# A cross-attention, sparse gated FFN and routed mixture kernel: the gate product in passes with other slots for its counts, the mixture of tiles 0 to 5 inside the last down group, one clearing of semaphores

## The edit

The gate product runs in 16 passes over 15 weight loads: the first chunk is used for tiles 0 to 3 and then at once for tiles 4 to 7, then come the other 7 chunks for tiles 0 to 3, then for tiles 4 to 7. The loads of the magnitudes and of s start after pass 8 and are spread out, and each of ScalarE's counts gets a slot of its own from a table. The up and down weights' buffers are placed elsewhere. The last down group weights, turns, mixes and adds all of tiles 0 to 5; routing and mixing stand between a step's two tiles, the last two steps take tile 6 first, and the batches of the choice of experts are (0,1,2), (3,4,5), (6), (7). The LayerNorms' semaphores belong to the section's own list, which is cleared once.

```diff
-    def __init__(self, nc, ctx, name):
-        sem = places(nc, ctx, name)[2]
+    def __init__(self, nc, ctx, name, sem=None):
+        sem = sem or places(nc, ctx, name)[2]
         self.stats = ctx.enter_context(nc.sbuf_tensor(name + "_stats", [P, 2, 6], F32))
         self.mv = ctx.enter_context(nc.sbuf_tensor(name + "_mv", [P, 2], F32))
         self.sd = ctx.enter_context(nc.sbuf_tensor(name + "_sd", [P, 1], F32))
         self.rs = ctx.enter_context(nc.sbuf_tensor(name + "_rs", [P, 1], F32))
-        self.steps_done = sem("steps_done")
-        self.var_ready = sem("var_ready")
-        self.sd_ready = sem("sd_ready")
+        self.steps_done = sem(name + "_steps_done")
+        self.var_ready = sem(name + "_var_ready")
+        self.sd_ready = sem(name + "_sd_ready")
...
-        ln1 = LayerNorm(nc, ctx, "fast_ln1")
-        ln2 = LayerNorm(nc, ctx, "fast_ln2")
+        ln1 = LayerNorm(nc, ctx, "fast_ln1", sem)
+        ln2 = LayerNorm(nc, ctx, "fast_ln2", sem)
         ROUNDS = 7
         START, SLOPE, WINDOW = 0.755, 5.3e-4, 4
         AIM = float(KEEP_OUT + WINDOW - 1)
         PAIRS = TILES // 2
         HT = TILES // 2
-        CHUNKS = 2 * NCH
-        SLOTS_G = CHUNKS * HT
+        PASSES = 2 * NCH
+        LOADS = PASSES - 1
+        SLOTS_G = PASSES * HT
...
-        GATE_ABS_AT = {36: 0, 37: 1, 44: 2, 54: 3}
-        GATE_ROUNDS_AT = (38, 55)
-        UP_ABS_AT = {4: 4, 5: 5, 12: 6, 19: 7}
-        UP_ROUNDS_AT = (6, 20)
-        GATE_SK_AT = {12: 0, 13: 1}
-        GATE_MAG_AT = {12: 3}
-        UP_SK_AT = {1: 2, 3: 3, 9: 4, 10: 5, 15: 6, 17: 7}
-        UP_MAG_AT = {0: 4, 1: 5, 3: 6, 9: 7}
+        GATE_ABS_AT = {40: 0, 41: 1, 51: 2, 60: 3}
+        GATE_COUNT_AT = {42: (0, 0), 44: (0, 1), 45: (0, 2), 46: (0, 3), 48: (0, 4), 49: (0, 5), 61: (1, 0), 63: (1, 1)}
+        UP_ABS_AT = {4: 4, 10: 5, 17: 6, 23: 7}
+        UP_COUNT_AT = {0: (1, 2), 1: (1, 3), 2: (1, 4), 3: (1, 5),
+                       11: (2, 0), 12: (2, 1), 13: (2, 2), 14: (2, 3), 15: (2, 4), 16: (2, 5),
+                       24: (3, 0), 25: (3, 1), 26: (3, 2), 27: (3, 3), 28: (3, 4), 29: (3, 5)}
+        GATE_SK_AT = {14: 0, 15: 1}
+        GATE_MAG_AT = {9: 2, 14: 3}
+        UP_SK_AT = {4: 2, 6: 3, 11: 4, 12: 5, 17: 6, 19: 7}
+        UP_MAG_AT = {0: 4, 4: 5, 6: 6, 11: 7}
         LOAD_X_AT = {0: 0, 12: 1, 30: 2}
         MIX_W_AT = 24
 
-        BATCHES = ((0, 3), (3, 6), (6, 8))
-        LN3_AT = {36: 0, 38: 1, 40: 2, 49: 3, 51: 4, 53: 5}
-        TURN3_AT = {47: 0, 49: 1, 51: 2, 53: 3, 55: 4, 57: 5}
-        ZT_AT = {49: 0, 51: 1, 53: 2, 55: 3, 57: 4, 59: 5}
-        ROUTE_AT = {48: 0, 50: 1, 52: 2, 54: 3, 56: 4, 58: 5}
-        H3_AT = {49: 0, 51: 1, 53: 2, 55: 3, 57: 4, 59: 5}
-        PICK_AT = {54: (0, 0), 56: (0, 1), 58: (0, 2), 60: (1, 0), 61: (1, 1), 63: (1, 2)}
-        SHARE_AT = {57: 0, 62: 1}
-        HW_AT = {58: 0, 60: 1, 63: 2}
-        TURN_HW_AT = {60: 0, 62: 1, 64: 2}
-        HWT_AT = {62: 0, 64: 1}
-        MIX_AT = {61: 0, 63: 1, 65: 2}
-        ADD_AT = {62: 0, 64: 1}
+        BATCHES = ((0, 3), (3, 6), (6, 7), (7, 8))
+        LN3_AT = {36: 0, 38: 1, 40: 2, 49: 3, 50: 4, 51: 5}
+        TURN3_AT = {47: 0, 48: 1, 49: 2, 51: 3, 52: 4, 53: 5}
+        ROUTE_AT = {47: 0, 48: 1, 49: 2, 51: 3, 52: 4, 53: 5}
+        ZT_AT = {49: 0, 50: 1, 51: 2, 53: 3, 54: 4, 55: 5}
+        H3_AT = {49: 0, 50: 1, 51: 2, 53: 3, 54: 4, 55: 5}
+        PICK_AT = {52: (0, 0), 53: (0, 1), 54: (0, 2), 56: (1, 0), 57: (1, 1), 58: (1, 2)}
+        SHARE_AT = {54: 0, 58: 1}
+        HW_AT = {54: 0, 55: 1, 57: 2, 59: 3, 60: 4, 61: 5}
+        TURN_HW_AT = {55: 0, 56: 1, 58: 2, 60: 3, 61: 4, 62: 5}
+        HWT_AT = {57: 0, 58: 1, 60: 2, 62: 3, 63: 4, 64: 5}
+        MIX_AT = {55: 0, 56: 1, 58: 2, 60: 3, 61: 4, 62: 5}
+        ADD_AT = {57: 0, 58: 1, 60: 2, 62: 3, 63: 4, 64: 5}
...
+        def pass_of(p):
+
+            if p < 2:
+                return p, 0
+            return (0, p - 1) if p <= NCH else (1, p - NCH)
+
+        def load_of(p):
+
+            return max(p - 1, 0)
...
+            def load_gate(n):
+                if n == 1:
                     sp.wait_ge(g_lo_done, 1)
+                if n == 2:
                     sp.wait_ge(exp_done, 2 * ASTEPS)
+                if n >= 3:
+                    sp.wait_ge(g_lo_done, n - 1)
+                sp.dma_start(g_raw[raw(n)][:, :, :], w_gate[pass_of(n + 1)[1] if n >= 1 else 0]).then_inc(g_full[raw(n)], 16)
+
+            def store_gate(p):
+                half, n = pass_of(p)
+                sp.wait_ge(g_copied, (p + 1) * HT)
                 sp.dma_start(s[half * HT * P:(half + 1) * HT * P, n * NJ:(n + 1) * NJ].rearrange("(t p) c -> p t c", p=P),
+                             res[p % 2][:, :, :]).then_inc(s_stored[p % 2], 16)
...
-            for c in range(CHUNKS):
-                if c + 2 < CHUNKS:
-                    load_gate(c + 2)
-                if c + 1 == CHUNKS:
-                    sp.wait_ge(g_done, (CHUNKS - 1) * HT)
+            load_gate(2)
+            for p in range(PASSES):
+                if 2 <= p and p + 1 < LOADS:
+                    load_gate(p + 1)
+                if p + 1 == PASSES:
+                    sp.wait_ge(g_done, (PASSES - 1) * HT)
                     load_up(0)
                     load_up(1)
-                store_gate(c)
-                if c + 1 == NCH:
-                    for j in range(2):
-                        sp.wait_ge(s_stored[j], 16 * (NCH // 2))
-                    for t in range(MAGS):
-                        load_mag(t)
+                if p in GATE_SK_AT:
+                    store_sk(GATE_SK_AT[p])
+                    load_sx(GATE_SK_AT[p] + 1)
+                if p in GATE_MAG_AT:
+                    load_mag(GATE_MAG_AT[p])
+                if p == NCH + 2:
                     load_sx(0)
-                if c in GATE_SK_AT:
-                    store_sk(GATE_SK_AT[c])
-                    load_sx(GATE_SK_AT[c] + 1)
-                if c in GATE_MAG_AT:
-                    load_mag(GATE_MAG_AT[c])
+                store_gate(p)
+                if p == NCH:
+                    sp.wait_ge(s_stored[0], 16 * (NCH // 2 + 1))
+                    sp.wait_ge(s_stored[1], 16 * (NCH // 2))
+                    load_mag(0)
+                    load_mag(1)
...
-            def add_in(gi):
+            def add_in(gi, i):
+                t = GROUPS[gi][i]
                 dve.wait_ge(xin_full, 16 * before(gi + 1))
-                dve.wait_ge(d_done, IC * (gi + 1))
-                for i, t in enumerate(GROUPS[gi]):
-                    for o in range(2):
-                        dve.tensor_tensor(xin[t][:, o * 512:(o + 1) * 512], bank[2 * i + o][:, :],
-                                          xin[t][:, o * 512:(o + 1) * 512], ALU.add).then_inc(added, 1)
+                if t == TILES - 2:
+                    dve.wait_ge(six_done, 1)
+                else:
+                    dve.wait_ge(d_done, IC * (gi + 1))
+                for o in range(2):
+                    dve.tensor_tensor(xin[t][:, o * 512:(o + 1) * 512], bank[2 * i + o][:, :],
+                                      xin[t][:, o * 512:(o + 1) * 512], ALU.add).then_inc(added, 1)
...
-            add_in(len(GROUPS) - 1)
+            add_in(len(GROUPS) - 1, 0)
             normalise3(6)
-            weight(3)
+            add_in(len(GROUPS) - 1, 1)
             normalise3(7)
-            add_out(2)
-            weight(4)
-            add_out(3)
-            weight(5)
             take_h3(6)
-            take_h3(7)
-            add_out(4)
-            pick(2, 0)
-            pick(2, 1)
-            add_out(5)
+            for r in range(2):
+                pick(2, r)
             weights3(2)
             weight(6)
+            take_h3(7)
+            for r in range(2):
+                pick(3, r)
+            weights3(3)
             weight(7)
+            dve.wait_ge(bad_summed, 1)
+            dve.tensor_copy(all_bad, bank[2][0:HD, 0:1]).then_inc(bad_copied, 1)
             add_out(6)
-            dve.wait_ge(bad_summed, 1)
-            dve.tensor_copy(all_bad, bank[6][0:HD, 0:1]).then_inc(bad_copied, 1)
             add_out(7)
...
+            def take_weights(n):
+                act.wait_ge(g_full[raw(n)], 16 * raw_loads(n))
+                if n == 1:
                     act.wait_ge(pv_done, ASTEPS)
                     act.wait_ge(paired, B * (PER - 1))
                 else:
-                    act.wait_ge(g_done, (c - 1) * HT)
-                act.copy(g_hi[c % 2][:, :, :], g_raw[raw(c)][:, :, :]).then_inc(g_hi_done, 1)
+                    act.wait_ge(g_done, n * HT)
+                act.copy(g_hi[n % 2][:, :, :], g_raw[raw(n)][:, :, :]).then_inc(g_hi_done, 1)
...
-                if q % HT == 0 and q // HT + 1 < CHUNKS:
-                    take_weights(q // HT + 1)
+                if q % HT == 0 and 2 <= q // HT < LOADS:
+                    take_weights(q // HT)
                 if q in GATE_ABS_AT:
                     measure(GATE_ABS_AT[q])
```

(124 more changed lines are left out.)

54 lines of the change are left out of this document (14 added, 40 removed).

## The program it belongs to

```python
x = x + cross_attention(layernorm(x), ctx, ctx, mask)      # 32 heads over 8 kv heads, 1601 keys
z = layernorm(x)
s = silu(z @ w_gate.T)                                     # [1024, 2752]
idx = top_k(-abs(s), I // 2)                               # in each row the smaller half
s = s.at[rows, idx].set(0.0)                               # is set to zero
x = x + (s * (z @ w_up.T)) @ w_down.T
z = layernorm(x)
logits = z @ router_w.T + router_b
topv, topi = top_k(softmax(logits), 2); gates = topv / sum(topv)
hw = einsum('nd,erd->ner', z, A) * w(gates, topi)
x = x + einsum('ner,eor->no', hw, Bm) * 0.5
```

## Baseline

| | before |
|---|---|
| time, median of 3 runs | 1501.64 us (lowest 1501.13) |
| the profiled execution's own time | 1502.54 us |
| its span | 1500.8 us |
| TensorE busy | 1397.6 us, 93% |
| VectorE busy | 989.9 us, 66% |
| ScalarE busy | 730.6 us, 49% |
| GpSimd busy | 910.0 us, 61% |
| mean granted TensorE clock | 0.973 of full |
| chain that ended last, by engine | PE 78%, DVE 12%, DMA 3%, ACT 2%, issue 2%, POOL 2% |

### Profiler output for the unedited kernel

One profiled execution on the slowest core, in us unless ns is written; L12 is line 12 of the kernel. 1 busy time (PEld: TensorE's weight loads), 2 busy tenths in 40 slices (PEclk: granted clock), 3 DMA queues, 4 the chain that ended last, 5 costly groups with the idle time before them and its releaser, 6 DMA issues.

```text
span 1500.8 us, 30308 instructions
## 1 busy us (share of the span) xinstructions
PE 1397.6 (93%) x12775; PEld 1030.0 (69%) x12775; DVE 989.9 (66%) x1328; ACT 730.6 (49%) x920; POOL 910.0 (61%) x425
## 2 busy tenths in 40 slices
PE   3999999999999999689988979999999999999965
PEld 3555555555555555689988977788887887887842
DVE  7788888888888888810009999897921323346652
ACT  1788888888888888332337261525111111111211
POOL 0599888889888888333432332332333987887830
PEclk9999999999999999889999999999999999999987
DMA  9023433323222320134463545737356777755512
GB/s 335 2 89 95 156 104 132 114 90 104 90 103 90 104 104 2 67 113 137 146 264 114 215 152 202 261 124 242 116 187 198 260 233 210 238 168 183 167 50 87
DMA packets 111601, 219.32 MB, mean 146 GB/s; under 512 B 8336, under 2 KB 84192, under 8 KB 106336
## 3 DMA queue, kind: packets, MB, share of 16 engines
q1 hardware_dynamic: 90352, 194.75, 38.1%
q10 hardware_dynamic: 21104, 22.55, 4.9%
HBM read 175.07 MB, written 42.21 MB: 145 GB/s over the span
## 4 chain that ended last, share of the span: by engine, by line
PE 78%; DVE 12%; DMA 3%; ACT 2%; issue 2%; POOL 2%; SPq 0%; DVEq 0%; ACTq 0%; POOLq 0%
PE fast_psum L1776 15%; PE fast_psum L1883 15%; PE fast_psum L1914 15%; PE fast_psum L1794 14%; PE fast_psum L1860 7%; PE fast_psum L1813 5%; DVE fast_below L1296 2%; DMA fast_g_raw<-w_gate 1%; PE fast_psum L1976 1%; DVE fast_ln_stats L98 1%; PE fast_psum L1820 1%; POOL fast_g_lo L1148 1%; PE fast_psum L1897 1%; PE fast_psum L1941 1%; PE fast_psum L1799 1%
## 5 line engine op out<-in xcount | busy, mean ns | idle before, releaser
L1226 DVE TENSOR_TENSOR fast_masked<-fast_psum,fast_mask_t 128x1024 f32<-128x1024 f32 (+1 forms) x416 | 488.2, 1218 | 69.4 <-PE fast_psum L1776 67.6
L1117 POOL TENSOR_TENSOR fast_pair<-fast_probs 128x1024 f32<-128x1024 f32 x192 | 457.1, 2383 | 108.4 <-ACT fast_probs L1547 49.2
L1547 ACT ACTIVATE fast_probs<-fast_masked 128x1024 f32<-128x1024 f32 (+1 forms) x416 | 437.5, 1058 | 65.6 <-DVE fast_masked L1226 50.7
L1776 PE MATMUL fast_psum<-fast_qT,fast_kraw 32*128 32x256 f32 (+1 forms) x3328 | 248.0, 404 | 1.5 <-DVE fast_masked L1226 0.8
L1794 PE MATMUL fast_psum<-fast_probs,fast_vraw 128*32 128x256 f32 (+1 forms) x3328 | 226.5, 386 | 0.8 <-ACT fast_probs L1547 0.8
L1776 PEld LDWEIGHTS fast_psum<-fast_qT,fast_kraw 32*128 32x128 f32 (+1 forms) x3328 | 154.5, 182 | 88.8 <-DVE fast_masked L1226 54.9
L1148 POOL TENSOR_TENSOR fast_g_lo<-fast_g_raw,fast_g_hi 128x2752 fp32r<-128x2752 f32 x15 | 91.8, 6120 | 173.3 <-ACT fast_g_hi L1601 151.3
L1860 PE MATMUL fast_psum<-fast_g_hi,fast_z_hi 128*128 128x344 f32 x512 | 168.8, 330 | 26.9 <-POOL fast_g_lo L1148 26.9
L1170 POOL TENSOR_TENSOR fast_d_lo<-fast_d_raw,fast_d_hi 128x1024 fp32r<-128x1024 f32 x66 | 166.3, 2520 | 5.3
L1860 PE MATMUL fast_psum<-fast_g_lo,fast_z_hi 128*128 128x344 f32 x512 | 167.1, 326 | 0.0
L1860 PE MATMUL fast_psum<-fast_g_hi,fast_z_lo 128*128 128x344 f32 x512 | 166.7, 326 | 0.0
(11 more groups left out here) (150 smaller groups left out, 1977.1 us busy)
## 6 DMA issues: line engine op xcount, KB each, us to landing
fast_d_raw<-w_down SPq DMA_DIRECT2D x63, 512.0 KB, 3.9
fast_kraw<-ctx_t SPq DMA_DIRECT2D x32, 800.5 KB, 6.1
fast_vraw<-ctx_nat SPq DMA_DIRECT2D x16, 1536.0 KB
fast_g_raw<-w_gate SPq DMA_DIRECT2D x16, 1376.0 KB, 7.6
s<-fast_res SPq DMA_DIRECT2D x16, 688.0 KB, 3.9
fast_mag<-s SPq DMA_DIRECT2D x8, 1376.0 KB, 10.1
fast_sx<-s SPq DMA_DIRECT2D x8, 1376.0 KB, 6.2
sk<-fast_sx SPq DMA_DIRECT2D x8, 1376.0 KB, 6.8
```

Source lines behind the costliest of these rows:

```text
L1117: pool.tensor_tensor(pair[:, n % PAIR_BUFS], both[:, :, 0, :], both[:, :, 1, :], ALU.add).then_inc(paired, 1)
L1226: dve.tensor_tensor(into, of, m, ALU.add).then_inc(mask_added, 1)
L1547: act.activation(probs[0:r, g % RING, hp * HALF:(hp + 1) * HALF], masked[0:r, h % SLOTS, :], ACT.Exp).then_inc(exp_done, 1)
L1776: last = pe.matmul(scores[0:r, (2 * g + hp) % SLOTS, h % 2, i * 256:(i + 1) * 256], kraw[b % BUFS][q, u, c * P:c * P + r], qT[q, b, u, :], ...
```

## Timing with the edit

Change in run time: -1.8%.

The changed kernel takes 1473.24 us, the median of four runs (1472.85 to 1475.14); the kernel before took 1502.55 us beside it. The ratio is 0.9821, 95% interval 0.9805 to 0.9836: faster by 1.8%, some 29 us in place of the forecast 45, and 0.24 us above the range. The likeliest outcome of the forecast, faster by over 2%, did not come. One of the four executions of the kernel before was slow (1985.22 us); the others took 1501.13 to 1503.45 us, and the ratio goes by fast executions alone.

A forecast was written before the change was run, and what follows sets the result against it. The prediction took TensorE to bound the kernel from the gate product onward, so a change pays only where TensorE waits. Its terms: 1501.6 - 37 - 12 + 8 - 2 = 1459 us; it predicted 1457 us, range 1443 to 1473.

The forecast's parts named there:

- faster by over 2%: Whole kernel: the outcome the prediction held likeliest, chance 0.88, against 0.1 for within 2% and 0.02 for slower.
- the 11.7 us for the second chunk's low part: Gate product: a TensorE wait; using chunk 0 twice gives TensorE another 15 to 19 us of work there.
- the up product unchanged: Up product: claimed to stay at its own rate, so it has no term in the sum.
- eight turns of z at 5 us: Gate product: eight turns of z standing inside it add some 5 us to the 246 us of its matmuls.
- the wait left at the handover, 4 us: Handover from gate to up product: TensorE's wait of 8.2 us was expected to shrink to about 4 us.
- 37 us for the gate product: Gate product: of about 41 us of waits and low clock, all but about 4 us go, minus 37.
- the mixture in the last down group, +8 us: Last down group: three mixes of 1.9 us each and some new waits of VectorE go in, plus 8.
- The forecast's strongest way to the other side: VectorE holds TensorE in each of 22 steps, late counts hold the up product; 43 us lost, about 1505 us.
- the three normalisations in a row: Down steps: VectorE, given normalisations in three consecutive steps and a mixture in every step, might hold TensorE; no separate size.
- the tail, -12 us: After the down product: 35.5 us shrink to one chain of about 23 us for tiles 6 and 7, minus 12.
- one clearing of semaphores, -2 us: End of the kernel: fewer clearings and barriers, minus 2 us.

## Looking back

### Why the prediction missed, and what made the kernel faster

**The main cause.** The kernel got faster, 1502.55 to 1473.24 us, because the up product starts 30.6 us earlier, at 870.7 in place of 901.3 us. What set that start before was the search for thresholds on VectorE: ScalarE's in-order queue held six counts of the second pair ahead of the last copies of gate banks, each needed a new threshold to count by (a cut) that VectorE gives every 4.9 us at best, and the up product waits for the last copy. ScalarE's timeline of the kernel before shows the last count and the copies behind it, which end 0.05 us before up starts:

```profile
897.52 2.59 ACT L1629 ACTIVATE fast_below<-fast_mag,fast_cut 128x2752 bf16<-128x2752 f32 x1 [5.68 <-DVE fast_cut L1325]
...
900.11 1.13 ACT L1592 ACTIVATE fast_res<-fast_psum 128x344 f32<-128x344 f32 x3
```

The change leaves two of these counts there and puts four behind the start of the up product. With all six ahead of the last copy again (at one place, gate slot 62), and everything else kept, TensorE waited 35.34 us at the handover to the up product, up started at 894.9 us, and the kernel took 1497.12 us: 24 of the 29 us were gone.

**Two thirds is idle time, one third is clock.** From 605 us to the start of up TensorE's idle time fell from 37.4 to 17.7 us. Its busy time fell too, from 258.9 to 248.0 us for the same matmuls (1593 and 1592 in the traces), at a mean granted clock of 0.94 and 1.00 of full up to its last gate matmul. The clock was low behind waits: in the kernel before it was 0.52 from 641 to 645 us, close to the lower of its two levels (1.2 GHz; the full one is 2.4), right behind the wait of 11.7 us, and 1.00 in the same stretch after. So a wait taken out of the gate product paid more than its own length.

**The counts don't do it alone.** With only these counts moved in the kernel before, it took 1517.02 us, 17 us more than its 1500.24: up started at 892.2 us, but SyncE's queue stood at the store of a searched tile, with the up weights behind it, and TensorE waited 24.95 us. With the later places for stores, magnitudes and counts in the up product as well it took 1486.11 us and up started at 886.7 us. The rest of the change in the gate product, the passes that use the first weight chunk twice and the places of loads and of the first pair's counts that go with them, brings it from there to 870.7 us. The waits for GpSimd's low parts fall by 23 us (25.2 to 2.0) and the wait at the handover grows by 11.5 us, which leaves 11 us less idle time and 5 us less busy time. So some 15 us of the earlier start are those of the tables of counts and queue and 16 those of the passes and what goes with them, which no run takes apart; with the counts left in the gate all of the rest is worth about 3 us.

**Right: which stage pays, and the first wait.** The forecast put the gain into the gate product, took the 11.7 us for the second chunk's low part as removed by using chunk 0 twice, and called the up product unchanged. The wait is gone, TensorE ran 146.66 us on end, and from the start of up to the last down group the kernels take 455.8 and 455.7 us. The forecast put eight turns of z at 5 us inside the gate product; six stand inside, some 5.5 us by the timeline, so the term holds.

**Mis-sized: the wait left at the handover, 4 us; it is 12.05 us.** The prediction took 37 us for the gate product, and 30.6 came. It took the rate of VectorE's search from rounds 4.9 us apart and left out that SyncE works through its waits in order. The first pair's search began 10 us earlier than before (778.0 in place of 788.2 us), but the store of its first tile was issued at 848.33 us, 2 us later than before (846.15). Tile 3's magnitudes and the first up weights wait for that in SyncE's queue, the weights were issued at 854.33 us, and ScalarE waited 15.4 us for the magnitudes. VectorE's small operations had stretched here too; this one is of VectorE's timeline of the changed kernel, and the next of GpSimd's:

```profile
835.34 6.18 DVE L1368 SCALAR_TENSOR_TENSOR fast_hit<-fast_top,fast_thr,fast_at_most 128x8 f32<-128x8 f32 x1
```

```profile
835.35 6.15 POOL L1163 TENSOR_TENSOR fast_g_lo<-fast_g_raw,fast_g_hi 128x2752 fp32r<-128x2752 f32 x1 [7.11 <-ACT fast_g_hi L1617]
```

The same operation takes 0.22 us for the next tile at 855.38 us, when GpSimd is idle. Four small operations stretched like this (3.46, 3.41, 3.69 and 6.18 us) add some 16 us to the search up to that tile's store; in the kernel before two stretched ones (3.47 us, and 7.38 for one that takes 3.08 undisturbed) add 7.6 us. The one of 3.69 us has a single input, so two inputs are not needed for it. No run takes the stretching out of the search, so what it is worth in the kernel's time is not shown. With nothing of the second pair ahead of the last gate copies and the first up weights loaded ahead of the first searched tile's store, the search and the queue still bound another place: up started at 859.1 us with 0.55 us of wait, TensorE waited 10.13 us at 947.9 us for up weights held behind tile 2's store, and the kernel took 1471.99 us, no less to within the intervals.

**Mis-sized: the mixture in the last down group, +8 us; it is +14.3 us.** The prediction charged three more mixes and some waits. TensorE's idle time in this group rose from 3.9 to 12.8 us, and its busy time from 92.8 to 98.2 us. Three mixes of 1.9 us each came into the stretch and 3.05 us of tile 7's last matmuls left it, so about half of the 5.4 us more is work (an estimate from these times). What holds TensorE is the choice of experts on VectorE (36 small operations that rank the router's logits and make the shares): with the choice of tiles 0 to 5 left out the group took 97.7 us in place of 111.0, the same matmuls took 94.1 us at a granted clock of 0.98 in place of 98.2 at 0.94, 3.6 us of idle time were left, and the kernel took 1459.94 us. Small operations of the choice end only with GpSimd's split of the down weights: 2.17 us for one of 0.17, and seven stretched ones add 11.7 us.

The choice itself is not new in this group. The kernel before makes it there as well, a few steps later; five of the operations were stretched, by 6.1 us, and TensorE idled only 3.9 us. So the change made the choice dear by where it put it: in consecutive steps with a routing in each, where it had stood in every second one, and more of it beside GpSimd's splits. How much is the place and how much the stretching, no run tells. The forecast's strongest way to the other side, that VectorE holds TensorE in the down steps, came true in part, but by another cause than the three normalisations in a row that it named; they stayed in the run without the choice and cost nothing that shows.

The Trainium skill, "SBUF — State Buffer", section "Who interferes with whom", says that a VectorE instruction with two SBUF inputs contends with a GpSimd instruction that reads SBUF, and that the later one blocks until the first has finished. By that rule, an operation issued just behind the start of a split takes as long as the split still has to run; the trace agrees, with 2.17 us behind a split of 2.45 us that began 0.32 us earlier and 6.18 us for one issued together with a split of 6.15 us, and with reductions of 0.17 us in between.

**Right: the tail, -12 us; it is -11.8 us.** With tiles 6 and 7 alone behind the down product, 35.5 us became 23.7, tile 7's last 3.05 us of down matmuls included. But this only gives back what the last group lost: with the mixture put back as it was, the kernel took 1469.46 us against 1473.24, and the profiled executions span 1471.9 and 1472.0 us. The mixture's part of the change is worth nothing, where the forecast had 4 us.

**Mis-sized: one clearing of semaphores, -2 us; it is about -0.6 us.** From the end of the last addition to the end of the span it took 10.2 us before and 9.6 after; no run isolated it.

Together these terms are 6.4 us up to the start of up, 6.3 us in the last group and 1.4 us at the end, which is what lies between the sum of 1459 and the measured 1473 us. The forecast itself, 1457, is 2 us below its own sum, without a reason given.

### What to carry to other kernels

Where a side computation with a chain of its own (here a search in rounds) sends work into the in-order queues of engines that also serve the main product, ask of each queue what stands behind each of its waits: a count ahead of the last bank copies, or a store of a searched tile ahead of a weight load, ties the product to the side chain. Moving one of them without the others can only move the wait, or make it worse, as 1517.02 us against 1500.24 shows. And do not cost small VectorE operations by their 0.17 us where GpSimd runs long two-input operations beside them. To group them where GpSimd is idle suggests itself, as they took 0.18 us there in the kernel before, but no run here tried it. When a wait of TensorE is costed, look at the granted clock behind it too: here a third of the gain up to the handover came from there.

### What the runs showed that was not expected

- A two-input VectorE operation on 128x24 elements took 2.17 and 2.19 us, and one on 128x8 6.18 us, each ending within about 0.1 us of the GpSimd operation beside it. The choice of experts for six tiles, 36 small operations in all, was worth 13.3 us of the last down group, 9.2 of idle time and 4.1 by the clock.
- Two operations with a single input stretched too: one of 128x2 took 3.69 us at 824.56 us and one of 128x3 took 2.31 us at 1400.27 us, each ending within 0.1 us of GpSimd's split beside it.
- Moving four counts behind a handover made the kernel before slower by 1% (ratio 1.0102): the earlier start was 9 us, the new wait 24.95 us.
- Removing 11.5 us of a wait of TensorE gave nothing that the intervals can tell (0.9808 against 0.9821); 10.13 us of it came back 89 us later.
- From 605 us to the start of up TensorE was busy 258.9 us before and 248.0 after with the same matmuls, at a mean granted clock of 0.94 and 1.00.
- Three lists of semaphores fewer to clear, each with a barrier, came with an end only 0.6 us shorter.
